# Two decoder layers on one core: the experts' products moved ahead of routing, the logits in 32-column groups, the last low halves on GpSimd, the next norm and attention products by token halves

### Which function is being tuned?

```python
# L0 ffn: NUM_EXPERTS, TOP_K, HIDDEN, INTER = 32, 4, 256, 96
router_logits = jnp.einsum('TD,DE->TE', x, gate)
routing_weights = jax.nn.softmax(router_logits, axis=-1)
top_k_weights, top_k_indices = jax.lax.top_k(routing_weights, TOP_K)
top_k_weights = top_k_weights / top_k_weights.sum(axis=-1, keepdims=True)
router_weights = router_weights.at[token_indices, top_k_indices].set(top_k_weights)
g, u = jnp.split(jnp.einsum('TD,EDF->TEF', x, gate_up_proj), 2, axis=-1)
gated = u * jax.nn.silu(g)
next_states = jnp.einsum('TEF,EFD->TED', gated, down_proj)
next_states = (next_states * router_weights[..., None]).sum(axis=1)
# the whole
x = _layernorm(x + _L0_attn_ref(x, ...))
x = _layernorm(x + _L0_xattn_ref(ctx_2048, ctx_2048, x, ...))
x = _layernorm(x + _L0_ffn_ref(x, ...))          # the change acts here
x = _layernorm(x + _L1_attn_ref(x, ...))         # and on the q and k products of this
x = _layernorm(x + _L1_xattn_ref(x, ...))
x = _layernorm(x + _L1_ffn_ref(x, ...))
```

### What was edited?

- The gate product, the up product and the multiplication of SiLU(gate) by up run six positions ahead of routing and down products. `H1` holds six results instead of two. Six positions of gate and up products stand between the logits and the turn of the routing weights, and the multiplications `gated(1)` to `gated(3)` are put between the steps of the choice on VectorE (behind the indices, and before the second and the fourth comparison).
- The first gate product comes before the logits. The logits are made with the gate's 32 columns stationary: four products of 256 token columns in four 32-column groups of the array, for each of the two halves of the width; ScalarE copies the result and TensorE turns it with two transposes.
- The casts of `sel`, `causalb` and `identb`, and the low halves of the next attention's weights (`wql`), are made by GpSimd ahead of the expert stage; `wql` was made behind it. The high and low halves of H get tiles of their own.
- The last four down products are reordered so that the first token half is done two positions earlier; their low halves are made by GpSimd, and the last routing products use freed banks.
- The LayerNorm behind the stage adds the second token half only after the scale of the first is ready. The first half is turned, and the first four q products of that half run, before the second half is turned; the q and k products go by token half, with the matmuls that need the low half of x last.
- The loops of the stage are written out on TensorE, VectorE, ScalarE and the DMA queue.

```diff
+QKV_BANKS = (4, 5, 0, 2)
+LAG = 6
+NP0 = 2 * NB0
+DOWN_ORDER = list(range(NP0 - 4)) + [NP0 - 4, NP0 - 2, NP0 - 3, NP0 - 1]
+POOL_LOWS = DOWN_ORDER[NP0 - 4:]
+ROUTE_BANKS = {NP0 - 5: 0, NP0 - 4: 3, NP0 - 3: 2, NP0 - 2: 0, NP0 - 1: 3}
...
+            HTh = sb_first("HTh", [P, 2, HALF])
+            HTl = sb_first("HTl", [P, 2, HALF])
...
-        H1 = take(2 * 512).rearrange("p (s n) -> p s n", s=2)
+        H1 = take(LAG * 512).rearrange("p (s n) -> p s n", s=LAG)
...
             for k in range(DK):
                 ins = pool.tensor_copy(wqh[k][:], wq1[:, k, 0:4 * D])
             ins.then_inc(wq_hi, 1)
-            with pool.Fori(1, NB0 // 2) as i:
-                split_moe(2 * i, 0)
-                split_moe(2 * i + 1, 1)
-            pool.wait_ge(down_done, 2 * NB0)
             pool.wait_ge(wq_hi, 1)
             for k in range(DK):
                 pool.tensor_tensor(wql[k][:], wq1[:, k, 0:4 * D], wqh[k][:].bitcast(F32), ALU.subtract)\
                     .then_inc(wq_split, 1)
+            pool.wait_ge(sel_in, 16)
+            pool.tensor_copy(sel[0:3 * NE0, :], selstage[0:3 * NE0, :]).then_inc(const_conv, 1)
+            pool.tensor_copy(causalb[:], cst[:, C_CAUSAL:C_CAUSAL + P]).then_inc(const_conv, 1)
+            pool.tensor_copy(identb[:], ident).then_inc(const_conv, 1)
+            with pool.Fori(1, NB0 // 2) as i:
+                split_moe(2 * i, 0)
+                split_moe(2 * i + 1, 1)
+            for k in range(NP0 - 4, NP0):
+                pool.wait_ge(hh_done, k + 1)
+                pool.tensor_tensor(HTl[:, k % 2, :], HT[:, k % 2, :], HTh[:, k % 2, :].bitcast(F32), ALU.subtract)\
+                    .then_inc(hl_pool, 1)
...
+            rotate(0, 0, 0)
+            rotate(0, 1, 0)
             for r in range(2):
...
-            spread(0, 0)
-            rotate(1, 0, 1)
-            rotate(1, 1, 0)
-            spread(0, 1)
-            rotate(1, 1, 1)
-            for b in range(1, B):
+                rotate(1, r, 0)
+                spread(0, r)
+            for r in range(2):
+                spread(1, r)
+            for w in range(2):
+                for r in range(2):
+                    rotate(w, r, 1)
...
+            def silu(i):
+                act.wait_ge(g_done, i + 1)
+                if i >= 2:
+                    act.wait_ge(gu_done, i - 1)
+                act.activation(SG[:, i % 2, :], bank[:, 3 * (i % 2), :], ACT.Silu).then_inc(silu_done, 1)
+            def high_half(i):
+                act.wait_ge(h_done, i + 1)
+                if i >= 2:
+                    act.wait_ge(down_done, i - 1)
+                act.activation(HTh[:, i % 2, :], HT[:, i % 2, :], ACT.Copy).then_inc(hh_done, 1)
...
+            silu(0)
+            act.wait_ge(lt_psum, 1)
+            act.activation(logitT, bank[:, 6, 0:2 * S], ACT.Copy).then_inc(lt_evac, 1)
             act.wait_ge(logits_shifted, 1)
             act.activation(e0, e0, ACT.Exp).then_inc(logits_exp, 1)
...
+            for i in range(1, NP0):
+                silu(i)
+                if i >= LAG:
+                    high_half(i - LAG)
+                if i % 2 == 1 and i >= 5:
+                    high_down((i - 5) // 2)
+            high_half(42)
+            high_down(22)
+            high_half(43)
+            high_half(44)
+            high_down(23)
+            for k in range(45, NP0):
+                high_half(k)
             norm_and_turn(2, high=True)
...
-                add(2 - 2 * lead)
-                link(add(3 - 2 * lead))
+                if not apart:
+                    add(2 - 2 * lead)
+                    link(add(3 - 2 * lead))
                 deviation_inverse(lead)
                 dve.tensor_tensor(shift[:], nmean[:], rstd[:, 4 * lead:4 * lead + 4], ALU.mult).then_inc(ln_scale, 1)
+                if apart:
+                    add(2 - 2 * lead)
+                    link(add(3 - 2 * lead))
                 statistics(1 - lead)
...
+            def gated(i):
+                dve.wait_ge(silu_done, i + 1)
+                dve.wait_ge(u_done, i + 1)
+                if i >= LAG:
+                    dve.wait_ge(h_done, i - LAG + 1)
+                dve.tensor_tensor(H1[:, i % LAG, :], bank[:, 1, :], SG[:, i % 2, :], ALU.mult).then_inc(gu_done, 1)
+            def routed(k):
+                p = DOWN_ORDER[k]
+                dve.wait_ge(r_done, k + 1)
+                dve.wait_ge(gu_done, p + 1)
+                if k - 2 >= NP0 - 4:
+                    dve.wait_ge(hl_pool, k - 2 - (NP0 - 4) + 1)
+                elif k >= 2:
+                    dve.wait_ge(hl_done, k - 1)
+                dve.tensor_tensor(HT[:, k % 2, :], bank[:, ROUTE_BANKS.get(k, 2), :], H1[:, p % LAG, :], ALU.mult)\
+                    .then_inc(h_done, 1)
+            def low_half(k):
+                dve.wait_ge(hh_done, k + 1)
+                dve.tensor_tensor(HTl[:, k % 2, :], HT[:, k % 2, :], HTh[:, k % 2, :].bitcast(F32), ALU.subtract)\
+                    .then_inc(hl_done, 1)
+            def low_down(n):
+                low_out(NH + n, n % 2)
+            gated(0)
             dve.wait_ge(logits_exp, 1)
-            chosen(e0, NE0, TOP0, hit, rest)
+            chosen(e0, NE0, TOP0, hit, rest, gated)
...
             link(dve.tensor_copy(rw3[:, :, 1, :], rest))
             dve.tensor_tensor(rw3[:, :, 2, :], rest, rw3[:, :, 1, :], ALU.subtract).then_inc(rw3_done, 1)
+            gated(4)
             dve.wait_ge(rwt_psum, 1)
             dve.tensor_copy(rwT[0:3 * NE0, :], bank[0:3 * NE0, 5, :].bitcast(BF16)).then_inc(rwt_done, 1)
...
-            norm(2, down_done, [2 * NB0 - 1] * 2 + [2 * NB0] * 2)
-            split_x(1)
+            gated(5)
+            for i in range(LAG, NP0):
+                routed(i - LAG)
+                gated(i)
+                low_half(i - LAG)
+                if i % 2 == 0:
+                    low_down((i - 6) // 2)
+            low_down(21)
+            routed(42)
+            routed(43)
+            low_half(42)
+            low_down(22)
+            low_half(43)
+            routed(44)
+            routed(45)
+            low_down(23)
+            routed(46)
+            routed(47)
+            norm(2, down_done, [NP0 - 2] * 2 + [NP0] * 2, apart=True)
+            split_x(1, 0)
...
-            n = 0
-            for w in range(2):
-                for r in range(2):
-                    for j in range(2):
-                        for dst, table in ((TC, cos), (TS, sin)):
+            for j in range(2):
+                for w in range(2):
+                    for r in range(2):
+                        if (j, w, r) == (0, 1, 0):
+                            split_x(1, 1)
+                        for t, (dst, table) in enumerate(((TC, cos), (TS, sin))):
+                            n = 8 * j + 4 * w + 2 * r + t
                             dve.wait_ge(qkv_psum, n + 1)
                             dve.tensor_tensor(dst[:, w, r, 4 * j:4 * j + 4, :],
-                                              bank[:, n % 4, :].rearrange("p (b t) -> p b t", b=4),
+                                              bank[:, QKV_BANKS[n % 4], :].rearrange("p (b t) -> p b t", b=4),
                                               table, ALU.mult).then_inc(rope_done, 1)
-                            n += 1
...
+            def logits():
+                pe.wait_ge(xt_act, 8)
                 for k in range(DK):
-                    ins = pe.matmul(bank[:, 4, b * NE0:(b + 1) * NE0], xT[:, k, b * S:(b + 1) * S],
-                                    wres[:, k, R_GATE:R_GATE + NE0], start=(k == 0), stop=(k == DK - 1))
-            ins.then_inc(logit_done, 1)
+                    for g in range(4):
+                        ins = pe.matmul(bank[32 * g:32 * (g + 1), 6, 0:2 * S], wres[:, k, R_GATE:R_GATE + NE0],
+                                        xT[:, k, 2 * g * S:2 * (g + 1) * S], start=(k == 0), stop=(k == DK - 1))
+                ins.then_inc(lt_psum, 1)
+            def turn_logits():
+                pe.wait_ge(lt_evac, 1)
+                to = bank[:, 4, 0:B * NE0].rearrange("p (g i e) -> p i g e", g=4, i=2)
+                for i in range(2):
+                    ins = pe.transpose(to[:, i, :, :], logitT[:, i * S:(i + 1) * S], ident)
+                ins.then_inc(logit_done, 1)
             def turn_router():
                 pe.wait_ge(rw3_done, 1)
+                pe.wait_ge(const_conv, 3)
                 rwt = bank[0:3 * NE0, 5, :].bitcast(BF16)
                 for b in range(B):
                     ins = pe.transpose(rwt[:, b * S:(b + 1) * S], rw3[:, b, :, :].rearrange("p c e -> p (c e)"),
                                        identb[:])
                 ins.then_inc(rwt_psum, 1)
-                pe.wait_ge(rwt_done, 1)
...
+            def gates(i):
+                n, j = i // 2, i % 2
+                pe.wait_ge(w_split, NH + n + 1)
+                if i < 2:
+                    pe.wait_ge(xt_hl, 2 + 2 * i)
+                else:
+                    pe.wait_ge(silu_done, i - 1)
```

(160 more changed lines are left out.)

70 lines of the change are left out of this document (16 added, 54 removed).

### Where does the old version spend its time?

How to read it: one execution, slowest core, us unless ns; L and a number is a source line. 1 busy time by engine, 2 the same in 40 slices (tenths; PEclk the granted TensorE clock), 3 DMA queues, 4 the chain that set the end, 5 groups by cost and what they waited for, 6 DMA issues and landing times. The chain is left out here.

```text
span 963.4 us, 14009 instructions
## 1 busy us (share of the span) xinstructions
PE 883.9 (92%) x4408; PEld 633.9 (66%) x4408; DVE 618.2 (64%) x1169; ACT 395.9 (41%) x895; POOL 260.1 (27%) x246
## 2 busy tenths in 40 slices
PE   5999999999797799999999799999879889999995
PEld 4788888887444588888888575444454466555554
DVE  3666656666599654554554656888649988555554
ACT  1554565555411333233233322767630046555541
POOL 3122122120395022122212233111048641144200
PEclk9999999999698799999999989999979979999999
DMA  7011101101012111111112200000001013011001
GB/s 280 23 45 44 33 33 44 44 23 55 12 50 69 32 43 49 49 33 49 49 34 67 84 1 1 1 1 1 1 0 47 19 45 145 3 58 58 1 1 44
DMA packets 21752, 40.16 MB, mean 42 GB/s; under 512 B 2544, under 2 KB 13552, under 8 KB 20464
## 3 DMA queue, kind: packets, MB, share of 16 engines
q1 hardware_dynamic: 21712, 39.66, 12.8%
HBM read 38.60 MB, written 1.05 MB: 41 GB/s over the span
## 5 line engine op out<-in xcount | busy, mean ns | idle before, releaser
L1260 PE MATMUL bank<-xTh,ringh 128*128 128x512 f32 x432 | 176.7, 409 | 12.0 <-DVE xTl L873 11.2
L1261 PE MATMUL bank<-xTl,ringh 128*128 128x512 f32 x432 | 173.3, 401 | 0.0
L1262 PE MATMUL bank<-xTh,ringl 128*128 128x512 f32 x432 | 172.3, 399 | 0.0
L1260 PEld LDWEIGHTS bank<-xTh,ringh 128*128 128x128 f32 x432 | 83.1, 192 | 30.5 <-DVE xTl L873 11.2
L1262 PEld LDWEIGHTS bank<-xTh,ringl 128*128 128x128 f32 x432 | 82.4, 191 | 20.0
L1261 PEld LDWEIGHTS bank<-xTl,ringh 128*128 128x128 f32 x432 | 83.1, 192 | 15.3
L851 ACT ACTIVATE SF<-bank 128x512 f32<-128x512 f32 x108 | 64.5, 598 | 60.8 <-DVE HF L1237 30.7
L1237 DVE TENSOR_TENSOR HF<-bank,SF 128x512 f32<-128x512 f32 x96 | 63.5, 687 | 34.8 <-PE bank L1607 31.2
L1077 DVE TENSOR_TENSOR arena<-bank,arena 128x512 f32<-128x512 f32 x48 | 33.2, 691 | 73.0 <-PE bank L1262 73.0
L793 ACT ACTIVATE Eh<-arena 128x512 fp32r<-128x512 f32 x48 | 30.3, 632 | 115.4 <-DVE arena L1081 115.4
L1296 PE MATMUL bank<-outh,Eh 128*128 128x256 f32 x192 | 63.5, 331 | 1.4 <-DVE El L1085 1.4
(11 more groups left out here) (214 smaller groups left out, 2018.7 us busy)
## 6 DMA issues: line engine op xcount, KB each, us to landing
ring<-w_attn SPq DMA_DIRECT2D x16, 384.0 KB, 3.2
ring<-w_moe SPq DMA_DIRECT2D x24, 256.0 KB, 2.7
lowraw<-w_low SPq DMA_DIRECT2D x6, 1024.0 KB, 5.8
toep<-toep SPq DMA_DIRECT2D x32, 128.0 KB, 2.1
outring<-w_down SPq DMA_DIRECT2D x24, 128.0 KB, 2.0
outring<-wo_attn SPq DMA_DIRECT2D x16, 128.0 KB, 2.0
ring<-w_ffn SPq DMA_DIRECT2D x6, 256.0 KB, 5.0
wq<-w_attn SPq DMA_DIRECT2D x1, 1344.0 KB, 13.3
```

What stands on the lines that cost most here:

```text
L1260: pe.matmul(o, ringh[:, slot, wc], xTh[:, k, halves[j]], start=(k == 0), stop=False)
L1261: pe.matmul(o, ringh[:, slot, wc], xTl[:, k, halves[j]], start=False, stop=False)
L1262: ins = pe.matmul(o, ringl[:, slot, wc], xTh[:, k, halves[j]], start=False, stop=(k == DK - 1))
```

### How long did it take before?

| | before |
|---|---|
| median of 3 runs | 962.76 us |
| lowest, highest | 962.2, 966.51 us |
| profiled execution, its own time | 965.18 us |
| span of its profile | 963.4 us |
| mean granted TensorE clock | 0.955 of full speed |
| busy: PE / PEld / DVE / ACT / POOL | 92% / 66% / 64% / 41% / 27% |

### What was predicted before the run?

TensorE, never idle between 340 and 540 us, was taken as the bound, leaving gains only at the expert stage's ends: 9.5 us at the start, net 3 at the end, 1 at the first scores; sum 13.5, predicting 949 us (943 to 957).

### What happened to the run time?

The kernel now needs 1.1% less time.

| | before | after |
|---|---|---|
| median, same chip | 964.3 us (4 runs, 962.2 to 966.51) | 951.24 us (4 runs, 949.23 to 958.17) |
| ratio of times | | 0.9892, 95% interval 0.9856 to 0.9928 |
| span of the profiled execution | 963.4 us | 950.8 us |
| its own time | 965.18 us | 952.59 us |
| mean granted clock | 0.955 | 0.963 |

The change makes the kernel faster by 1.1%, inside the forecast range. The two medians lie 13.1 us apart; the ratio stands for 10.4 us, its interval for 6.9 to 13.9. These are the page's first lines and its row of granted clocks after the change.

A forecast was written before the change was run, and what follows sets the result against it.

The forecast's parts named there:

- Both waits at the router covered by 14 us of products, 4.5 us: Start of expert stage: ten more gate and up products cover TensorE's 4.79 and 0.78 us waits, saving about 4.5 us.
- Cheaper logits, 3 us: Start of expert stage: logits in column groups cost 0.99 us or twice that, plus two transposes, instead of 5.56: 3 us less.
- The earlier first product saves 1 us: Start of expert stage, where TensorE waits 1.62 us for x: the first product comes earlier, saving 1 us.
- The clock behind the wait, 1 us: Start of expert stage: the clock, which fell again during the wait, gives some 1 us.
- Start in sum, forecast 9.5 us: Start of expert stage: covered waits, cheaper logits, earlier first product and clock together save 9.5 us.
- First q products 5 us earlier, 2 us given back: End of expert stage: early first half brings q products 5 us earlier; transposes, late low x, slower GpSimd return 2; net 3.
- 1 us at the first scores: First attention scores behind the expert stage: keys rotated earlier give 1 us more.
- The strongest way to the other side: Written-out loop: chains through three engines hold TensorE back 0.4 us at each of 48 positions, costing 19 us, 968 us; slower 0.05.

The follow-up runs named there:

- both halves together: Changed kernel with the norm adding both halves before the first scale, both turned before the first q product, low half of x split in one go: 953.71 us, ratio 0.9929.

### Why was the prediction right?

The forecast was 949 us from 962.76, a drop of 13.8 us; measured were 951.24 us, by the medians a drop of 13.1 us and by the ratio of 10.4 (6.9 to 13.9). The range of 943 to 957 us allowed any drop from 6 to 20 us, so that lying in it says little; the mechanism has to be judged by the runs.

The main cause was the one forecast: six positions of gate and up products, which need no routing weights, now run on TensorE while VectorE chooses the experts. Before, TensorE waited 4.79 us for the choice and 0.78 us for its turned copy, and worked at half clock around it. With the products of positions 2 to 5 and their multiplications put back behind the choice, and nothing else of the change undone, TensorE waited 8.64 us and the ratio to before went from 0.989 to 0.997, 7.7 us of the gain of 10.4, with intervals apart. The stretch from the end of the convolution to the first attention scores grew from 273.9 to 284.7 us (284.7 in the kernel before), in an execution 5 us slower than the median of its kernel. With the last down products, their low halves and the norm by halves undone instead, and this start kept, 8.0 of the 10.8 us of that stretch remained, and about half of the gain in time. These shares do not add up to a whole: each was measured by taking one part out of the changed kernel.

Where the start gained can be read from the starts of the rows, up to the first routing product. The waits of 5.57 us went and 2.41 us of waits for the multiplications came; the logits took 5.37 us and now take 1.13 with their transposes; the first work on x began 2.07 us later. That is 5.3 of 5.8 us; the rest is mostly work at half clock (estimate). All waits of TensorE in that stretch, the norm's included, came to 10.8 us before and to 10.9 after: the covered waits were replaced by others, 1.3 us of them only because the transposes ahead of the norm took 1.97 us in the traced execution, at full clock, and 3.25 in that of the kernel before.

Point by point:

- **Both waits at the router covered by 14 us of products, 4.5 us: right, but not whole; 3.2 us.** The forecast said that ten more products ahead of the turn cover the choice (they are nine, 12.6 us; the tenth lies behind it) and that the multiplications put into it lengthen VectorE's chain by a few us. They did: the chain from the logits' maximum to the routing weights' last part went from 10.3 us to 14.6. The forecast left out that TensorE waits for the multiplications too. The one behind the choice was 2.24 us late for the next up product, an earlier one 0.17. Two us of the chain were a cast of 1.24 us instead of 0.20 and an addition of 1.40 instead of 0.42, both during GpSimd's weight splits; no run took these splits away.
- **Cheaper logits, 3 us: right in kind; 4.2 us in the trace, 2 us in the times.** Eight products of 256 columns in four 32-column groups took 1.07 us where the 16 narrow ones took 5.56. With the narrow ones put back they took 6.87 us and the median time rose by 0.2% of the kernel, 2 us, with intervals that overlap; in the execution traced, the slowest of ten, in which the clock stayed at 1.2 GHz through them, the start took 9.7 us more. The float32 product of 512 columns in the convolution takes 0.86 us in the chain of waits, so eight of half its width one after another would be about 3.4 us (estimate), 3.4 times the 1.00 us from their start to the next product's. "TensorE: Matmul & The Clock Gate" in the Trainium skill, under "Measured speedup vs the span model", gives 2.38 times for three column tiles. No run here has three tiles; with four this estimate from the trace gives 3.4 times.
- **The earlier first product saves 1 us: wrong; it cost 2.1 us.** TensorE's first work on x after the norm (the logits before, the first gate product now) started 12.56 us behind the turn of the convolution's result before, and 14.63 us after. This was the term that failed on the start. The casts of `sel` and the split of the next attention's weights, moved to GpSimd just there, held VectorE in the norm: 3.48 us for four normalisations instead of 1.38, 1.60 us for a 128x4 addition instead of 0.17. With the casts back on VectorE the normalisations took 1.38 us, the first product started 12.95 us behind that turn, still not earlier than before, and the stretch to the last down product was 1.1 us shorter. That the split of the weights held the addition is read from the rows alone. The prediction had counted GpSimd's work as free at the start and dear at the end.
- **The clock behind the wait, 1 us: right in kind.** Before, the six matmuls behind the first routing product took 2.73 us, and the turn of the routing weights 1.09; afterwards the turn took 0.61 us, and six such matmuls take 1.40. What the other terms leave of the start's gain is 1.6 us (estimate).
- **Start in sum, forecast 9.5 us: 6.9 us in the traces.** The stretch to the last down product shrank by 5.8 us, and 1.1 us more were lost in it at the end, where GpSimd makes a low half (what a float32 value has beyond its high half) in 1.29 us and VectorE in 0.69; with the last four back on VectorE that stretch was 1.1 us shorter. Behind the missing 2.6 us stand 3.1 in the term of the first product (1 us gained was forecast, 2.1 were lost) and 1.3 in the waits for the multiplications; the logits and the clock gave 1.8 us more than their terms. That the sum came near is in part luck: its errors lie on both sides.
- **First q products 5 us earlier, 2 us given back: about right.** They started 6.3 us earlier behind the last down product, 1.3 us went back between them and the scores, and 1.1 us in the slower low halves: net 3.9 us against 3. The reasons seem to have been weighted wrongly. Taking up the first half alone (sum, norm, turn, q products) started the q products 3.15 us earlier, but in the traces the scores came at the same time without it, since the q and k products took 25.6 us instead of 22.5: the first eleven matmuls ran at half clock, and eight transposes stood among them. The kernel without it was slower by 0.4% in the times, with intervals that overlap. Finishing the first half's down products one position earlier brought 1.8 us at the q products and 0.9 at the scores.
- **1 us at the first scores: did not come.** The waits of 0.87 and 0.91 us there are unchanged.

The strongest way to the other side, waits at each of the 48 positions, did not show: TensorE was busy 20.00 of every 20 us from 340 to 520 us.

"SBUF — State Buffer" in the Trainium skill, under "Who interferes with whom", says that VectorE and GpSimd share a pair of ports, and that the second to issue blocks fully when VectorE's copy, cast or tensor-scalar operation runs in a two-port mode; it also says that a VectorE instruction with two SBUF inputs contends with a GpSimd instruction that reads SBUF. The traces agree with the first: the held addition ended at 306.69 us with GpSimd's subtraction at 306.66, the held cast of 128x64 at 326.52 with GpSimd's weight split at 326.47.

What stays open: how much of the 5.0 us behind the last down product belongs to each of its parts. The traced stretches give 2.8 us to the three parts that were undone together, the times about half of the gain. Single executions differ by several us: in the 35 runs of the kernel before that stand beside the experiments, those with a mean granted clock of 0.960 took 959.3 to 959.8 us, those with 0.949 took 965.8 to 966.8. The lag of six was not put alone into the kernel before, so what it adds without the new logits and the new first product is open. The move of `wql` ahead of the stage was not tried alone: before, it held VectorE in the norm behind the experts (1.10 us for the 128x4 addition), now it does so in the norm ahead of them (1.60 us).

### What carries over to other kernels?

Where a chain of small operations on another engine decides something, look for work of the waiting engine that doesn't need the decision, and buy the buffers to run ahead: here four more tiles of 128x512 took away the waits of 4.79 and 0.78 us and brought 2.41 us of new ones. Then check what the engine still waits for inside the covered stretch, since multiplications placed behind the chain come as late as the chain. "Idle" GpSimd time is not free next to VectorE: before moving casts or splits there, see what VectorE does in those microseconds. And a product that starts earlier at half clock can end no earlier: follow the gain to the point where the next stage begins.

### What did the runs show of the hardware that I had not expected?

- In one execution with the narrow logits put back, PE was busy all the time from 315 to 325 us and the granted clock stayed at 0.50 (1.2 GHz): 2.7 us of 512-column matmuls, 6.87 us of products with 32 moving columns, then 512-column matmuls again, 5.3 us into which it rose to 2.4 GHz.
- In the kernel with both halves together the q products started at 2.4 GHz, though TensorE had been idle for 1.58 us and had made 4.12 us of transposes at a granted clock of 0.59 before that; in the changed kernel, after 1.91 us of transposes at 1.00 and 2.01 us idle, they started at 1.2 GHz.
- A small operation of VectorE lasted until GpSimd's own had ended: 1.60 us for a 128x4 addition that takes 0.17, ending at 306.69 us with GpSimd's subtraction at 306.66.
